# Four weight subtractions moved from VectorE to GpSimd in a recommendation kernel

### Which function is being tuned?

```python
x_embeds = emb_W[fld, discrete_x]
h = jnp.concatenate([x_embeds.reshape(x_embeds.shape[0], -1), dense_x], axis=1)
h = jax.nn.relu(_bn_eval(h @ W1 + b1, bn1_g, bn1_b))
h = jax.nn.relu(_bn_eval(h @ W2 + b2, bn2_g, bn2_b))
h = jax.nn.relu(_bn_eval(h @ W3 + b3, bn3_g, bn3_b))
dnn_logits = h @ Wout + bout
for W in (cin_W0, cin_W1, cin_W2):
    cin_out = jnp.einsum('bcd,bnd,fcn->bfd', xj, x0, W)
    ...
return linear_logits + dnn_logits + cin_logits
```

### What was edited?

Four pieces, (1, 2), (1, 3), (2, 0) and (2, 1), are subtracted by GpSimd after it has issued the gathers of tile 1 and before those of tile 2. VectorE keeps three pieces, one at step 0 of chunk 3 and two at step 4. TensorE waits for both engines' pieces before the first output of layers 1 and 2.

```diff
-LOWS = {(3, 0): [(1, 2), (1, 3), (2, 0), (2, 1)], (3, 4): [(2, 2), (2, 3), (3, 0)]}
+LOWS = {(3, 0): [(2, 2)], (3, 4): [(2, 3), (3, 0)]}
+POOLLOWS = [(1, 2), (1, 3), (2, 0), (2, 1)]
...
+        wl_pool = sem("wl_pool")
...
+                if t == 1:
+                    for n, j in POOLLOWS:
+                        pool.wait_ge(wh_done[n - 1], j + 1)
+                        k, raw, high, low = (slice(j, j + 1), d1raw, W1H, W1L) if n == 1 else \
+                            (slice(2 * j, 2 * j + 2), d2raw, W2H, W2L)
+                        nc.gpsimd.tensor_tensor(low[:, k, :], raw[:, k, :], high[:, k, :].bitcast(fp32),
+                                                ALU.subtract).then_inc(wl_pool, 1)
...
-                    pe.wait_ge(wl_done[n - 1], (2 * EARLYK + K0 - EARLYK, K1 // 2, 1)[n - 1])
+                    pe.wait_ge(wl_done[n - 1], (2 * EARLYK, 2, 1)[n - 1])
+                    if n < 3:
+                        pe.wait_ge(wl_pool, 2 * n)
```

### What does the profiler show before the change?

The page is one execution under the profiler, slowest core; times in us unless marked ns, Lnnn a source line. Parts: engine busy times, 40 slices in busy tenths (PEclk is TensorE's granted clock), DMA queues, the critical chain, the costliest instruction groups (busy, mean ns, idle before and its releaser), DMA issues.

```text
span 458.1 us, 6652 instructions
## 1 busy us (share of the span) xinstructions
PE 438.0 (96%) x2375; PEld 378.5 (83%) x2375; DVE 384.2 (84%) x441; ACT 234.3 (51%) x345; POOL 247.1 (54%) x213
## 2 busy tenths in 40 slices
PE   1998989889999999999999999999999999999998
PEld 1996777678888878888888888888888878888987
DVE  5458889999887999998988999898877999787781
ACT  1156565556453664467445564655445555545341
POOL 5777878878777788777717884587600000000000
PEclk9999999999999999999999999999999999999999
DMA  8991543354656665655655566666655455544400
GB/s 302 375 329 26 165 131 105 93 149 103 155 152 177 176 167 155 159 165 156 172 161 169 160 170 168 171 157 166 175 154 161 145 160 174 166 143 135 117 1 2
DMA packets 46924, 71.77 MB, mean 157 GB/s; under 512 B 9287, under 2 KB 17835, under 8 KB 46890
## 3 DMA queue, kind: packets, MB, share of 16 engines
q1 hardware_dynamic: 40234, 69.51, 48.3%
q0 software_dynamic: 6656, 1.82, 5.6%
HBM read 66.34 MB, written 4.96 MB: 156 GB/s over the span
## 4 chain that ended last, share of the span: by engine, by line
PE 77%; DVE 11%; ACT 5%; issue 4%; DMA 3%; SPq 1%; DVEq 0%; ACTq 0%
PE psA L481 8%; PE psB L482 8%; PE psA L471 7%; PE psA L472 7%; PE psB L476 7%; PE psB L473 7%; PE psO L512 7%; PE psO L509 7%; PE psO L511 6%; DVE Qb L891 4%; ACT QHb L663 3%; PE psA L414 2%; PE psB L414 2%; DMA w2raw<-in_w2c 2%; PE psX L405 1%
## 5 line engine op out<-in xcount | busy, mean ns | idle before, releaser
L392 POOL DMA_INDIRECT E<-in_table,idx x208 | 246.8, 1187 | 82.5 <-issue 62.4
L663 ACT CAST QHb<-Qb 127x1024 fp32r<-127x1024 f32 (+1 forms) x95 | 99.8, 1051 | 132.3 <-DVE Qb L891 130.9
L901 DVE TENSOR_TENSOR QLb<-Qb,QHb 127x1024 fp32r<-127x1024 f32 (+1 forms) x95 | 116.2, 1231 | 18.9 <-ACT QHb L663 18.3
L891 DVE TENSOR_TENSOR Qb<-R,S 127x1024 f32<-127x1024 f32 (+1 forms) x93 | 113.7, 1222 | 17.0 <-PE psB L482 8.9
L471 PE MATMUL psA<-QHb,AH 127*128 127x512 f32 (+1 forms) x192 | 76.5, 398 | 4.5 <-ACT QHb L663 4.1
L481 PE MATMUL psA<-QLb,AH 127*128 127x512 f32 (+1 forms) x192 | 75.6, 394 | 1.3 <-DVE QLb L901 0.8
L472 PE MATMUL psA<-QHb,AL 127*128 127x512 f32 (+1 forms) x192 | 75.1, 391 | 0.0
L482 PE MATMUL psB<-QLb,BH 127*128 127x512 f32 (+1 forms) x192 | 75.1, 391 | 0.0
L476 PE MATMUL psB<-QHb,BL 127*128 127x512 f32 (+1 forms) x192 | 74.9, 390 | 0.0
L473 PE MATMUL psB<-QHb,BH 127*128 127x512 f32 (+1 forms) x192 | 74.9, 390 | 0.0
L669 ACT ACTIVATE A<-psO,shift,scale 128x256 f32<-128x256 f32 x56 | 31.5, 563 | 49.4 <-PE psO L512 49.3
(11 more groups left out here) (168 smaller groups left out, 675.4 us busy)
## 6 DMA issues: line engine op xcount, KB each, us to landing
R<-XD SPq DMA_DIRECT2D x93, 234.0 KB
S<-XD SPq DMA_DIRECT2D x62, 234.0 KB
TRS<-XD SPq DMA_DIRECT2D x78, 80.0 KB
XD<-X SPq DMA_DIRECT2D x62, 78.0 KB
TQ<-XD SPq DMA_DIRECT2D x26, 156.0 KB
E<-in_table,idx POOLq DMA_INDIRECT x208
w1raw<-in_w1c SPq DMA_DIRECT2D x3, 832.0 KB, 11.9
d1raw<-in_W SPq DMA_DIRECT2D x1, 2048.0 KB, 19.7
```

What stands on the lines that cost most here:

```text
L392: pool.indirect_dma_start(E[p][:, ND + f, :], None, table, bass.IndirectOffsetOnAxis(ap=idx[:, t, f:f + 1], axis=0), element_offset=f * V ...
L663: copy(grouped(c, g, QHb, QHs)[p, :, :], grouped(c, g, Qb, Qs)[p, :, :]).then_inc(qh_done, 1)
L891: last = tt(Qb[g][p, :, :], R[p, g:g + 1, :].broadcast_to([p.stop, 2, CW]), S[c % 2][p, :, :], ALU.mult)
L901: last = tt(grouped(c, g, QLb, QLs)[p, :, :], grouped(c, g, Qb, Qs)[p, :, :], grouped(c, g, QHb, QHs)[p, :, :].bitcast(fp32), ALU.subtract)
```

### How fast was the old version?

| | before |
|---|---|
| median of three runs (us) | 460.79 |
| lowest and highest run (us) | 460.72, 461.95 |
| profiled execution, own time (us) | 459.97 |
| its span (us) | 458.1 |
| granted TensorE clock, mean | 0.999 |
| TensorE busy | 438.0 us, 96% |
| VectorE busy | 384.2 us, 84% |
| ScalarE busy | 234.3 us, 51% |
| GpSimd busy | 247.1 us, 54% |

### What did the forecast say?

VectorE sets the pace around chunk 3, TensorE is almost unbroken from about 104 us. VectorE loses 8.4 us against 4.6 won: +3.8, less a little overlap, about 3 us slower, 463.8 us, range 457.5 to 467.5.

### Faster or slower?

New time over old: 1.0142, so slower.

The changed kernel is slower: 467.84 us, median of four runs (466.75 to 469.44), beside 460.75 us before (four runs, 460.23 to 461.95). The ratio is 1.0142, with a 95% interval of 1.0096 to 1.0187. The profiled execution took 466.75 us and its span is 464.9 us, 6.8 us more than before.

What follows compares the result with a forecast made beforehand.

Steps and rivals of the forecast that it cites:

- VectorE is held up at twice the length of its own piece: Before chunk 4, four GpSimd subtractions cost VectorE 9.4 us, twice 4.7, less about 1 us idle: 8.4 us.
- the collision from GpSimd's gathers: Gathers take 1.38 to 1.44 us, 1.96 beside VectorE's paired subtractions; GpSimd subtractions reading two tiles should hold VectorE up.
- four pieces less on VectorE win 3 to 4.6 us: Before chunk 4, removing 4.7 us of VectorE pieces wins 3 to 4.6 us, part running into tile 1's input.
- a little overlaps what does not collide: Work that does not collide overlaps a little, taking the +3.8 us loss to about 3 us.
- what is won or lost before chunk 4 reaches the end: TensorE is busy almost without a break from about 104 us, so earlier gains or losses should reach the end.
- The other side: Engines barely collide, chunk 4 about 3 us earlier, tile 2's gathers slip harmlessly 5 to 10 us: 458.0 us; faster 0.35.

### Why the prediction had the sign and the mechanism, and under half the size

The main cause of the loss: GpSimd's subtractions read two tiles in SBUF while VectorE runs its own operations with two tiles in SBUF, and the two engines take turns. Each of the four subtractions made one VectorE operation about 2.2 us longer (0.69 to 2.89, 1.23 to 3.37, 1.22 to 3.38, 0.69 to 2.85 us), 8.7 us in all, in a stretch where every VectorE operation feeds the next chunk. Added alone, with nothing taken from VectorE, the subtractions made chunk 4 start 8.2 us later and the kernel take 468.78 us, beside 461.26 before. With GpSimd occupied just as long (11.8 us) by fills that read nothing, no VectorE operation grew.

- Forecast 463.8 us, 457.5 to 467.5, slower at 0.52; measured 467.84, with a ratio of 1.0142 (1.0096 to 1.0187). The direction held, the median lies 0.3 us above the range. I forecast 3 us of loss and 7.1 came.
- That VectorE is held up at twice the length of its own piece, 9.4 us, less 1 us of its idle time, 8.4 us: held. It was 8.7 us on VectorE's rows and 8.2 us at chunk 4, the piece on GpSimd taking about 2.1 us of its own where VectorE takes 1.2. The doubling was an assumption from no row; that it came so near is luck. The section "Who interferes with whom" of the Trainium skill's page "SBUF — State Buffer" says that a VectorE instruction with two SBUF inputs contends with a GpSimd one that reads SBUF and not with one that only writes it. The traces agree with both halves: beside the added subtractions the four VectorE operations took 2.85 to 3.38 us, beside the fills 0.69 to 1.23 us. No run separates the reading from the kind of the instruction, or one tile read from two.
- The prediction read the collision from GpSimd's gathers, 1.38 to 1.44 us and 1.96 beside VectorE's paired subtractions. That pointed the right way, but the 1.38 to 1.44 us were no undisturbed length: of tile 0's 26 gathers in the kernel before, 25 took 0.94 or 0.95 us. No run isolates what makes a gather longer.
- That four pieces less on VectorE win 3 to 4.6 us, with 4.6 in the sum: this is the step that failed. With the pieces gone and no collision, chunk 4 started at 92.5 to 92.7 instead of 94.83, 2.2 to 2.3 us won. VectorE ran into two waits that its pieces had covered: 1.44 us for tile 1's rounded input, and 0.5 to 0.8 us for the load of the factor R. I named the first and then put the uncut 4.6 in the sum. With the offsets taken out that the profiles already had before the collision (0.25 us later where the subtractions were only added, 0.28 us earlier in the change), the collision is 7.9 us, less 2.3 gives 5.6, and 5.6 us is what the change shows at chunk 4.
- That a little overlaps what does not collide, 0.8 us off: this failed too. Of 8.7 us on the rows 7.9 reached chunk 4, so 0.8 us was absorbed in all, and the 1 us of idle time had counted that already.
- That what is won or lost before chunk 4 reaches the end: held for the loss. The copy of each chunk's sum was 5.28 us late in chunk 4 and 5.64 in chunk 31. A gain did not keep as well: with GpSimd filling each piece once, 2.16 us won in chunk 4 were 0.18 us in chunk 31 of the profiled execution, and 1.3 us in the median of the runs. On top of the loss came 1.15 us in the last instructions, where TensorE's clock fell to 1.2 GHz before its last matmuls. I didn't foresee that, and its cause stays open: VectorE's last wait was 2.00 us also where the subtractions were only added, 1.45 us with two of them moved and 0.85 us with the fills, but each is a single execution.
- The other side, that the engines barely collide and the gathers of tile 2 slip by 5 to 10 us without being missed, 458.0 us: with GpSimd occupied only for 3.7 us by fills and the gathers 3.4 us late, the kernel took 458.85 us, near that price. But a longer slip is not harmless by itself. In the change tile 2's gathers started at 85.33 instead of 73.81, and no engine waited for them; the chunks were late as well. With no collision and GpSimd occupied for the same 11.8 us, ScalarE waited 6.55 us for tile 2's rows in chunk 5 and the kernel took 465.80 us. There the gathers started 15.2 us late, in the change 11.5 us; an estimate from these is a wait of 6.55 less 3.7, near 3 us, for the change's own slip, more than the 2.3 us won; it is a low one, since tile 2's gathers took 42.0 us from first to last in the change and 38.6 us there. So by this estimate the change would hardly have gained had the engines not collided: the late gathers were a second price, hidden behind the first.

### What carries over to other kernels?

Before arithmetic moves from a VectorE without gaps to an idle-looking GpSimd, ask what VectorE runs at that moment: here, beside operations on two SBUF tiles, each GpSimd subtraction of two tiles cost VectorE about its whole length, so the move had to win more on VectorE than GpSimd's length (1.2 us moved for about 2.2 us lost). Look for it in the length of each neighbouring operation, before and after, and not among the waits, since the profile books it as busy time. And price work that moves into an in-order queue twice: once for the engine that it collides with, and once for what stands behind it in the queue, here a tile's gathers; the relief counts only up to the next wait that the removed work had covered.

### What did the runs show of the hardware?

- VectorE and GpSimd took turns, one operation each: with four GpSimd subtractions issued back to back, four VectorE operations in a row were longer by 2.14 to 2.20 us, and GpSimd's later ones took 3.35 us, about one VectorE operation more than its own 2.1 us. I had expected some of them to overlap.
- Fills by GpSimd of 128x1024 (about 0.95 us each) beside the same VectorE operations left these at 0.69 and 1.22 to 1.23 us.
- A TensorE clock that falls in a stall needn't cost anything: from 84.09 to about 87.5 us of the changed kernel the matmuls ran at 1.2 GHz, mostly 0.63 us instead of 0.39 each, and TensorE still waited 0.27 us for VectorE's next operand.
